# Row stores of a scan moved from SyncE's DMA queue to GpSimd's

## What was changed

The two functions `store_row` and `store_row_spectra` now stand outside SyncE's program and take the engine as an argument. The 512 finished rows are stored by GpSimd, which runs through them with nothing between; SyncE keeps the loads of x and of row spectra and the stores of row spectra. The final wait for the stores is GpSimd's too. Buffers, semaphores and the form of each DMA stay as they were.

```diff
+        def store_row_spectra(eng, n):
+            hb, pp = divmod(n, 2)
+            for x in range(2):
+                eng.wait_ge(v_copied, v_last(n))
+                dst = V_dram[VR // VCH * hb:VR // VCH * (hb + 1), :, 2 * pp + x].rearrange("n p m -> p n m")
+                eng.dma_start(dst, VS[v_slot(n, x)].rearrange("p (n h) d -> p n (h d)", h=VCH)
+                             ).then_inc(v_stored[v_slot(n, x)], 16)
+
+        def store_row(eng, t):
+            eng.wait_ge(out_done, 2 * t + 2)
+            if t % 2 == 0:
+                eng.dma_start(out_rows[t], out_rows_sb[t % 4]).then_inc(stored[t % 4], 16)
+            else:
+                eng.dma_start(out_rows[t, :, 0:BG], out_rows_sb[t % 4][:, 0:BG]).then_inc(stored[t % 4], 16)
+                eng.dma_start(out_rows[t, :, BG:B], out_rows_sb[t % 4][:, B - 1:BG - 1:-1]).then_inc(stored[t % 4], 16)
...
         @block.sync
...
             for t in range(H):
-                if t >= 1:
-                    store_row(t - 1)
                 if t % CH == 0 and t // CH + 4 < CHUNKS:
                     load_chunk(t // CH + 4)
                 if t % VCH == 0 and t // VCH + 2 < H // VCH:
                     load_spectra(t // VCH + 2)
                 piece = piece_at(t - 1)
                 if piece is not None and piece[1] == 7:
-                    store_row_spectra(piece[0])
-            store_row(H - 1)
-            for slot in range(4):
-                sp.wait_ge(stored[slot], 16 * (1 + slot % 2) * (H // 4))
+                    store_row_spectra(sp, piece[0])
...
         @block.gpsimd
...
             load_modes(pool, 0)
+
+            for t in range(H):
+                store_row(pool, t)
+            for slot in range(4):
+                pool.wait_ge(stored[slot], 16 * (1 + slot % 2) * (H // 4))
```

More of the change, by code:

```diff
@@ L320, in _ @@
                                              ).then_inc(lv_in[pp], 16)
[L322 to L328, removed]
             def load_spectra(v):
@@ L342, in load_chunk @@
                     sp.dma_start(x_in[c % 2][:, h], x_rows[CH * c + h]).then_inc(xin_in[c % 2], 16)
[L344 to L350, removed]
             load_modes(sp, 1)
@@ L355, in _ @@
             for n in range(2):
-                store_row_spectra(n)
+                store_row_spectra(sp, n)
             load_spectra(0)
```

## What the kernel has to compute

```python
# layer 0
xf = rfft2(group_norm(x), axes=(1, 2))
low = einsum('bxyc,xycd->bxyd', xf[:, :32, :32, :], W)
x = x + irfft2(zero_padded(low), s=(512, 512), axes=(1, 2))

# layer 1
def step(carry, row):                       # row: [8, 512, 32]
    r = relu(conv5_along_width(row + carry) + b)
    return r, r
_, out_rows = lax.scan(step, zeros, rows_of(group_norm(x)))
x = x + out_rows
```

## Where the time went without the edit

| | before |
|---|---|
| time, median of 3 runs | 3422.07 us (3421.18 to 3422.11) |
| the profiled execution: its own time, its span | 3425.62 us, 3423.8 us |
| TensorE matmul busy | 3232.1 us (94%) |
| VectorE busy | 2483.3 us (73%) |
| ScalarE busy | 2007.2 us (59%) |
| GpSimd busy | 54.9 us (2%) |
| DMA queue 1 (hardware), share of 16 DMA engines | 84.5% |
| DMA queue 0 (GpSimd's, software), share of 16 DMA engines | 0.5% |
| start of the convolution of three rows in a row, in the scan | 2001.67, 2006.46, 2011.27 us |
| 1400 to 1500 us: TensorE, VectorE busy; DMA share | 100.00 us, 80.12 us; 0.85 |
| GpSimd issues its eight loads of `load_modes`, at 791.09 us | 6.20 us in all |

### Its profile

One profiled execution on the slowest core, in us unless ns is written; L12 is line 12 of the kernel. 1 busy time (PEld: TensorE's weight loads), 2 busy tenths in 40 slices (PEclk: granted clock), 3 DMA queues, 4 the chain that ended last, 5 costly groups with the idle time before them and its releaser, 6 DMA issues.

```text
span 3423.8 us, 96433 instructions
## 1 busy us (share of the span) xinstructions
PE 3232.1 (94%) x39702; PEld 1640.4 (48%) x39702; DVE 2483.3 (73%) x4701; ACT 2007.2 (59%) x3988; POOL 54.9 (2%) x100
## 2 busy tenths in 40 slices
PE   6999999954799999999999999999999999999998
PEld 2333333333555555555555555555555455555554
DVE  4666566613487877787877878778888788888887
ACT  5666666612466665666656666656666566666665
POOL 1000000000000000000000000000000000000000
PEclk9999999966899999999999999999999999999999
DMA  9999999848788889888798888888888988888886
GB/s 404 420 409 406 409 408 405 351 61 200 228 229 227 229 229 263 234 231 228 223 260 239 230 231 228 251 239 231 233 228 240 255 231 237 232 235 228 240 235 180
DMA packets 1201341, 896.88 MB, mean 262 GB/s; under 512 B 73744, under 2 KB 1157136, under 8 KB 1168016
## 3 DMA queue, kind: packets, MB, share of 16 engines
q1 hardware_dynamic: 1195152, 885.40, 84.5%
q0 software_dynamic: 3504, 4.81, 0.5%
q10 hardware_dynamic: 2256, 0.52, 0.1%
HBM read 584.43 MB, written 306.18 MB: 260 GB/s over the span
## 4 chain that ended last, share of the span: by engine, by line
PE 86%; DMA 10%; issue 2%; DVE 1%; SPq 1%; ACT 0%; ACTq 0%; DVEq 0%
PE ps L592 41%; PE ps L551 14%; PE ps L618 9%; PE ps L420 9%; DMA arena<-in_x_dram 8%; PE ps L571 7%; PE ps L443 2%; PE ps L507 2%; DMA row_spectra<-arena 1%; PE ps L431 1%; PE ps L493 1%; SPq L293 1%; DMA arena<-modes_out 0%; DMA modes_out<-arena 0%; DVE arena L779 0%
## 5 line engine op out<-in xcount | busy, mean ns | idle before, releaser
L592 PE MATMUL ps<-arena,conv_w 64*64 64x512 f32 x12288 | 1455.8, 600 | 6.7 <-issue 6.7
L694 ACT ACTIVATE arena<-ps,bias 128x512 f32<-128x512 f32 x1024 | 703.2, 687 | 941.0 <-PE ps L592 878.3
L914 DVE SCALAR_TENSOR_TENSOR arena<-ps,neg_bias,arena 128x512 f32<-128x512 f32 x1022 | 767.0, 751 | 477.8 <-PE ps L592 431.2
L592 PEld LDWEIGHTS ps<-arena,conv_w 64*64 64x64 f32 x12288 | 432.8, 133 | 722.3 <-issue 719.2
L926 DVE TENSOR_TENSOR arena<-ps,arena 128x512 f32<-128x512 f32 x1024 | 654.0, 680 | 4.1 <-PE ps L618 4.1
L551 PE MATMUL ps<-arena,tables 64*128 64x256 f32 x4096 | 558.1, 393 | 18.5 <-DVE arena L904 17.3
L654 ACT ACTIVATE arena<-arena 128x512 f32<-128x512 f32 x640 | 408.5, 644 | 249.1 <-DMA arena<-in_x_dram 249.1
L420 PE MATMUL ps<-arena,tables 128*64 128x512 f32 x2048 | 485.4, 613 | 54.7 <-DMA arena<-in_x_dram 54.7
L618 PEld LDWEIGHTS ps<-tables,arena 64*128 64x128 f32 x8192 | 333.9, 138 | 418.1 <-issue 418.1
L711 ACT ACTIVATE arena<-ps,norm 128x256 f32<-128x256 f32 x1024 | 492.4, 567 | 2.1 <-PE ps L571 2.1
L618 PE MATMUL ps<-tables,arena 64*128 64x64 f32 x8192 | 447.5, 229 | 1.9 <-DVE arena L926 1.5
(11 more groups left out here) (68 smaller groups left out, 846.9 us busy)
## 6 DMA issues: line engine op xcount, KB each, us to landing
arena<-in_x_dram SPq DMA_DIRECT2D x256, 1024.0 KB, 15.8
arena<-in_x_dram SPq DMA_DIRECT2D x512, 512.0 KB, 6.5
out_dram<-arena SPq DMA_DIRECT2D x256, 512.0 KB, 6.3
out_dram<-arena SPq DMA_DIRECT2D x512, 256.0 KB, 4.0
row_spectra<-arena SPq DMA_DIRECT2D x16, 2048.0 KB, 14.7
arena<-row_spectra SPq DMA_DIRECT2D x64, 512.0 KB, 3.9
arena<-modes_out SPq DMA_DIRECT2D x40, 128.0 KB, 11.4
arena<-in_L_conv_W_dram SPq DMA_DIRECT2D x128, 32.0 KB, 2.0
```

What stands on the lines that cost most here:

```text
L592: last = nc.tensor.matmul(ps[4 + g][to:to + 64, :], conv[rows, m, :], moving(g, m)[rows], start=(m == 0), stop=(m == 2))
L694: nc.scalar.activation(r[g][t % 2], ps[4 + g][:, :], ACT.Relu, bias=bias[:, 0:1]).then_inc(r_done, 1)
L914: nc.vector.scalar_tensor_tensor(u[g][:, :, :, 1:P + 1], ps[4 + g][:, :].rearrange("p (a q j) -> p a q j", a=2, q=2), neg_bias[:, 0:1], gx ...
```

## A guess before measuring

The prediction took TensorE to set the scan's time, with VectorE's waits for x also on the path. It summed 3422 - 12 (waits regained) + 3.5 (later end) to about 3414 us, range 3397 to 3440 us.

## Measured

Change in run time: +0.62%.

| | before | after |
|---|---|---|
| time, median of 4 runs | 3421.62 us | 3444.74 us (3440.78 to 3446.15) |
| ratio of after to before | | 1.0062, 95% interval 1.005 to 1.0074 |
| span of the profiled execution | 3423.8 us | 3444.0 us |
| VectorE's waits for x, from 880 us on | 24.6 us | 39.3 us |
| of these, behind the first row of the scan | 19.2 us in four waits | 34.2 us in four waits |

The account below looks back on a forecast made before the run.

Parts of the forecast that it names:

- TensorE sets the pace of a row and a row store has slack: In the scan, TensorE sets the 4.80 us row; moving a store that lands within four rows takes nothing off the path.
- the x load goes out earlier: Behind the 4 MB spill, the x load, held back to 1350.03 us, would go out right behind the spill.
- half of the 24.6 us of waits for x come back, 12 us less: VectorE's five waits for x: half counted as regained, since the same bytes share the DMA engines; about 12 us, an estimate.
- Its way to the slower side: None of the x waits comes back and only the tail grows: about 3426 us; no chance of its own given.
- the waits for x could shrink at all: Premise that moving row stores off SyncE's queue shortens VectorE's 24.6 us of waits for x; about 12 us counted on.
- the end comes 3 to 4 us later: At the program's end, GpSimd's last stores land later than SyncE's half-row stores (4.0 us); 3.5 us in the sum.
- GpSimd might disturb VectorE, or store so late that VectorE waits for row buffers: In the scan, strongest slower case: 0.1 us more per row gives 3477 us; slower by over 0.2% overall had chance 0.25.
- GpSimd can issue the stores in time: In the scan, at 0.78 us per DMA issue, one or two stores fit in each 4.80 us row.

## Afterwards

### Why the prediction was wrong

The kernel got slower by 23 us (3421.62 to 3444.74 us), and 3414 us was forecast, with a range up to 3440. The main cause: in four places of the scan, behind each 4 MB spill of row spectra, three finished rows (1.5 MB) are now stored at the same time as the next x load and take DMA bandwidth from it, while one queue had kept them behind it. VectorE's four waits for x behind the spills grew from 19.2 to 34.2 us, and the scan by 15.4 us. With just these 12 of 512 rows on GpSimd the scan lost 15.5 us, 12.6 of it in waits for x and 3.1 in waits for row buffers. With the same 12 stores at a quarter of their bytes the waits for x were 19.5 us and the kernel took 3424.03 us. With these 12 put back and the other 500 left on GpSimd the kernel took 3421.94 us, the time of before (3420.76 us beside it).

**That TensorE sets the pace of a row and a row store has slack: right.** No row outside the four places took longer. A held-up store cost nothing that could be measured: with all rows on GpSimd, but the third row behind each spill held there until x had landed, GpSimd stood 17.2 us and the kernel took 3418.81 us.

**That the x load goes out earlier: right, and worth nothing as long as later stores pass it.** It was issued at 1343.57 us instead of 1350.03. The row stores that had stood ahead of it did not keep the DMA engines from working: from 1338 to 1350 us these moved 361 to 387 GB/s in both kernels.

**That half of the 24.6 us of waits for x come back, 12 us less: this step failed.** The waits grew to 39.3 us. The step took the same bytes and the same DMA engines as a reason for a smaller gain, and did not ask in which order the bytes go. Its way to the slower side had the waits stay as they were (3426 us); that they could grow was not among its rivals. SyncE's queue had been an order of urgency: spill, two rows, x load, then the rows that were finished meanwhile. Those rows (88 to 90 at the first spill) have the time until their buffer is needed four rows later, while VectorE needs x at once. On a queue of their own they start when they are ready. At the first spill the load of x, issued 6.5 us earlier, was there 6.2 us later on the clock (1365.18 against 1359.01 us), of which 2.9 us lie ahead of the scan and 3.3 us are a longer wait (8.52 against 5.21 us).

The Trainium skill, on its page "DMA: Bandwidth & Descriptors", section "Issuing engines are not separate DMA queues", says that DMAs issued by several engines run on the same 16 DMA engines and interleave, and that issuing from several only saves issue time. The trace agrees on the sharing: between 1338 and 1365 us GpSimd's queue took 31.5% of the DMA engines and SyncE's 73.4%, where SyncE's had 99.2% before. Here it mattered which bytes went first: the scan took 15.4 us more.

**That the waits for x could shrink at all: right under a condition, and far less than 12 us.** When the late rows were held back on GpSimd until x had landed, the waits for x in the scan fell from 19.2 to 14.5 us. That needs the order that the change gave up. The scan of this kernel was 8.9 us shorter in its trace; 4.3 us of that lies in the four rows behind the stalls: TensorE's granted clock stayed at 1.00 in two of them, where it fell in all four before. In the median of its executions the kernel gained nothing that is clear of noise (ratio 0.9994, 0.9985 to 1.0003).

**That the end comes 3 to 4 us later: right in kind, too large.** The span behind the last row grew from 3.7 to 5.6 us, by 1.9 us. The size was taken from GpSimd's loads, 8.2 us to land, but its half-row stores land in 5.2 us against SyncE's 4.0.

**That GpSimd might disturb VectorE, or store so late that VectorE waits for row buffers: did not happen.** VectorE's two large operations kept their 751 and 680 ns, and the trace shows no wait for a row buffer after the change. That GpSimd can issue the stores in time was right: 0.90 us for a whole row, 0.76 + 0.75 us for two halves, in a row of 4.80 us.

What stays open: the profiled execution lost 20.2 us, 15.4 of them in the scan, 1.9 behind it and 2.9 ahead of its first row, where both programs run the same instructions. The medians differ by 23 us. A part of this gap is known: the profiled execution of before took 3425.62 us, 4.0 us above the median of its kernel, and that of after 3446.15 us, 1.4 us above. So what a scan lost against the trace of before may be understated, and what it gained overstated: the kernel with the 12 rows put back had a scan 3.6 us shorter and a median 1.2 us longer than before. Whether those 2.9 us belong to the change or to the spread of single executions was not tested; the other kernels reached the first row between 2.7 us before and 0.6 us after the kernel before. Nor is it shown what decides whether the clock falls behind a stall.

### What to carry to other kernels

A shared DMA queue is also a schedule: in this kernel, what stood behind an urgent load took no bandwidth from it. Before moving transfers to a queue of their own, look for the places where the DMA engines are full and a compute engine waits for a load, and count the bytes that would no longer be behind that load; at the measured full rate they give a first estimate of the price (here 4.2 us a spill, against 3.2 to 4.2 measured). If other things speak for the second queue, let its non-urgent transfers wait there for the landing of the urgent one, as long as their buffers allow; here that took the loss away, with every row on the second queue.

### What the runs showed of the hardware

GpSimd's stores went in larger packets. Moving 268 MB of row stores took 536,576 packets (1,195,152 - 658,576) off SyncE's hardware queue, 500 bytes each, and added 77,824 to GpSimd's (81,328 - 3,504), 3.4 KB each. They also took less of the DMA engines: 24.3% of the span (24.8 - 0.5) instead of 28.8% (84.5 - 55.7). The row spectra's spill, on an unchanged queue, took longer to land: a median of 18.1 us for the eight late 2 MB stores against 13.5 us before.

SyncE's issues get long behind a spill, GpSimd's do not. Before, SyncE stood 6.93 us at one row store behind the spill; after, GpSimd's issues of row stores never took longer than 0.91 us.

A stall of VectorE and TensorE for x can cost a second time. The row behind a stall took 4.7 to 4.8 us where TensorE's granted clock stayed at 1.00, and 5.9 to 7.4 us where it was 0.64 to 0.81 in the mean of the row; from 2672 to 2676 us in the kernel before it was 0.50, the lower level of 1.2 GHz. It fell in 23 of the 28 stalls of these seven kernels. The length of the wait for x did not decide it alone: behind one of 4.66 us it stayed, behind one of 3.56 us it fell.
